# Six of eight attention output tiles: normalised in transposed form through DRAM instead of by transposes and VectorE

## The edit

Of the eight pairs, pairs 0 to 5 (`SENT` = 6) no longer go through TensorE and VectorE's `norm`. SyncE writes `osb` to DRAM, reads the sums back spread over 128 partitions (`den`, 128 x 32) and the value rows packed in 64 partitions (`o_rows`); a period later VectorE takes the reciprocal of `den`, SyncE writes it to DRAM and reads it back repeated 8 times (`rec_rows`), and GpSimd multiplies the two into `attnT`. The transposes of the first three quarters of `attn` and the copies after them are gone. Pairs 6 and 7 stay as they were.

```diff
+    SENT = NG // 2 - 2
...
-                if j == 1 and g > 0 and g % 2 == 0:
-                    next_slot(("out", g // 2 - 1))
+                if j == 1 and g == 2 * (SENT + 1):
+                    next_slot(("out", SENT))
...
+            def send_out(pair):
+                sp.wait_ge(o_saved, pair + 1)
+                sp.dma_start(o_dram[pair], osb[:]).then_inc(o_out, 16)
+            def bring_out(pair):
+                half = P // 2 * (pair % 2)
+                by_row = o_dram[pair].rearrange("(i r) t -> i r t", r=P // G)[:, 0:WIDE].rearrange(
+                    "i (e r) t -> e i r t", e=2)
+                sp.wait_ge(o_out, 16 * (pair + 1))
+                for e in range(2):
+                    sp.dma_start(den[e * P // 2:(e + 1) * P // 2, :],
+                                 by_row[e, :, HD].rearrange("i (c t) -> i c t", c=P // G // 2)).then_inc(den_in, 16)
+                if pair >= 2:
+                    sp.wait_ge(aT_by_pool, pair - 1)
+                for e in range(2):
+                    sp.dma_start(o_rows[half + e * G * HD:half + (e + 1) * G * HD],
+                                 by_row[e, :, 0:HD]).then_inc(o_in[pair % 2], 16)
+            def repeat_rec(pair):
+                half = P // 2 * (pair % 2)
+                sp.wait_ge(rec_done, pair + 1)
+                sp.dma_start(rec_dram[pair].rearrange("h t -> (h t)").rearrange("(p t) -> p t", p=P),
+                             den[:]).then_inc(rec_out, 16)
+                sp.wait_ge(rec_out, 16 * (pair + 1))
+                sp.dma_start(rec_rows[half:half + P // 2], rec_dram[pair].unsqueeze(1).to_broadcast(
+                    [2 * G, HD, T])).then_inc(o_in[pair % 2], 16)
...
 # SyncE, period(g): after load_group(g + 3) and load_shift(g + 1)
+                sent = g // 2 - 1 if g % 2 == 0 and 0 < g // 2 <= SENT else None
+                if sent is not None:
+                    send_out(sent)
                 if g < B_TILES:
                     turn_words(g)
                 ...                      # the load of one expert's weights
+                if sent is not None:
+                    bring_out(sent)
+                if g % 2 and 0 < g // 2 <= SENT:
+                    repeat_rec(g // 2 - 1)
...
 # GpSimd, once its work for the second batch's queries and keys is done
+            def scale_out(pair):
+                half = slice(P // 2 * (pair % 2), P // 2 * (pair % 2 + 1))
+                pool.wait_ge(o_in[pair % 2], 48 * (pair // 2 + 1))
+                nc.gpsimd.tensor_tensor(attnT[pair // 2][half], o_rows[half], rec_rows[half],
+                                        ALU.mult).then_inc(aT_by_pool, 1)
+                pool.wait_ge(aT_by_pool, pair + 1)
...
 # ScalarE, save_o(pair)
+                if 0 < pair <= SENT:
+                    act.wait_ge(o_out, 16 * pair)
...
 # VectorE, period(g)
-                    if j == 1 and g > 0 and g % 2 == 0:
-                        norm(g // 2 - 1, max_pair[slot_no_of["out", g // 2 - 1] % 2][:, 0, :])
+                    if j == 1 and g == 2 * (SENT + 1):
+                        norm(SENT, max_pair[slot_no_of["out", SENT] % 2][:, 0, :])
+                    if j == TB - 1 and g % 2 and 0 < g // 2 <= SENT:
+                        dve.wait_ge(den_in, 32 * (g // 2))
+                        nc.vector.reciprocal(den[:], den[:]).then_inc(rec_done, 1)
...
-            for c in range(DC):
-                dve.wait_ge(aT_done, c + 1)
-                nc.vector.tensor_copy(attnT[c], bank[c][:]).then_inc(aT_by_dve, 1)
...
-            dve.wait_ge(aT_done, 3)
-            nc.vector.tensor_copy(attnT[2], bank[1][:]).then_inc(aT_by_dve, 1)
...
 # TensorE, first_batch(piece)
-                    for c in range(DC):
-                        transpose_attn(c, c)
                 elif piece == 1:
                     pe.wait_ge(wo_scaled, B)
-                    pe.wait_ge(aT_by_dve, DC)
+                    pe.wait_ge(aT_by_pool, TB)
                     wo_product(0, 3)
                 elif piece == 2:
                     pe.wait_ge(cols_saved, 1)
                     wo_product(1, 2)
-                    transpose_attn(2, 1)
...
 # TensorE, period(g)
-                    if j == 1 and g > 0 and g % 2 == 0:
+                    if j == 1 and g == 2 * (SENT + 1):
                         ...              # transpose_o
...
+            pe.wait_ge(aT_by_pool, SENT)
             wo_half(2, X1_BANKS[0], 0)
```

More of the change, by code:

```diff
@@ L58, in adaln_attention_moe_kernel @@
     routed_dram = nc.dram_tensor("routed_scratch", (E * CAP, D + TAGS), F32, kind="Internal").ap()
+    o_dram = nc.dram_tensor("o_scratch", (SENT, P, T), F32, kind="Internal").ap()
+    rec_dram = nc.dram_tensor("rec_scratch", (SENT, 2 * G, T), F32, kind="Internal").ap()
     x1_dram = nc.dram_tensor("x1_scratch", (S, D), F32, kind="Internal").ap()
@@ L166, in adaln_attention_moe_kernel @@
         xn = pbuf[:, 0:S * D // P].rearrange("p (t d) -> p t d", t=NT)
+        o_rows, rec_rows = (attn[:, k].rearrange("p q t -> p (q t)") for k in range(2))
+        den = attn[:, 2, 0, 0:2 * G * T // P]
         hT = attn[:].rearrange("p a b c -> p (a b c)").rearrange("p (c s) -> p c s", c=DC)
@@ L258, in adaln_attention_moe_kernel @@
         w_in = [sem(f"w_in{k}") for k in range(2)]
-        aT_done, aT_by_dve, aT_by_act, wo_done = map(
-            sem, ("aT_done", "aT_by_dve", "aT_by_act", "wo_done"))
+        aT_done, aT_by_pool, aT_by_act, wo_done = map(
+            sem, ("aT_done", "aT_by_pool", "aT_by_act", "wo_done"))
+        o_out, den_in, rec_done, rec_out = map(sem, ("o_out", "den_in", "rec_done", "rec_out"))
+        o_in = [sem(f"o_in{k}") for k in range(2)]
         var2_done, rstd2_done, h2_done, h2T_done, h2T_by_dve, h2T_by_act = map(
@@ L514, in _ @@
             pool.wait_ge(kx_by_pool, 16 * PARTS)
+            def scale_out(pair):
[4 more added lines that the diff above has]
+                pool.wait_ge(aT_by_pool, pair + 1)
+            scale_out(0)
             pool.wait_ge(rows_in, 16)
@@ L526, in _ @@
                 link(nc.gpsimd.tensor_tensor(gate, gate, sign, ALU.mult))
+            scale_out(1)
             pool.wait_ge(wo_in, 32)
@@ L546, in _ @@
                            zeros_row[:].unsqueeze(1).to_broadcast([P, E, D + TAGS])).then_inc(routed_zero, 16)
+            for pair in range(2, SENT):
+                scale_out(pair)
             for b in range(B):
@@ L713, in _ @@
             gate_exps(0)
-            act.wait_ge(aT_done, 4)
+            act.wait_ge(aT_done, 1)
             nc.scalar.copy(attnT[3], bank[0][:]).then_inc(aT_by_act, 1)
@@ L848, in norm @@
                 nc.vector.reciprocal(rden[:], dens).then_inc(rden_done, 1)
-                dve.wait_ge(rden_done, pair + 1)
+                dve.wait_ge(rden_done, pair + 1 - SENT)
                 for e in range(2):
@@ L1296, in first_batch @@
                 if piece == 0:
-                    pe.wait_ge(slot_taken, slot_no_of["out", NG // 2 - 2] + 1)
+                    pe.wait_ge(slot_taken, slot_no_of["out", SENT] + 1)
                     pe.wait_ge(cols_in, 16)
@@ L1309, in first_batch @@
                     wo_product(1, 2)
-                    transpose_attn(2, 1)
                 elif piece == 4:
-                    pe.wait_ge(aT_by_dve, DC + 1)
                     transpose_h2(0)
@@ L1340, in period @@
                         values(g - 1, TB - 1)
-                    if j == 1 and g > 0 and g % 2 == 0:
-                        n = slot_no_of["out", g // 2 - 1]
-                        pe.wait_ge(o_saved, g // 2)
+                    if j == 1 and g == 2 * (SENT + 1):
+                        n = slot_no_of["out", SENT]
+                        pe.wait_ge(o_saved, SENT + 1)
                         pe.wait_ge(slot_taken, n - 1)
```

## What the kernel has to compute

```python
h = _layernorm(x) * (1 + ca) + sa
Q, K, V = h @ Wq.T + bq, h @ Wk.T + bk, h @ Wv.T + bv        # rope on Q and K
scores = einsum('bhqd,bhkd->bhqk', Q, repeat(K, 4)) / sqrt(8)
attn = einsum('bhqk,bhkd->bhqd', softmax(scores), repeat(V, 4))
x = x + ga * (attn as (b, t, 256) @ Wo.T + bo)
h = _layernorm(x) * (1 + cb) + sb
x = x + gb * moe(h)                                          # 8 experts, 128 slots each, gelu
```

## Baseline

| what | value |
|---|---|
| time, median of 3 runs | 312.32 us |
| the profiled execution: time / span of the profile | 312.77 / 311.1 us |
| TensorE busy | 294.2 us, 95% |
| VectorE / ScalarE / GpSimd busy | 219.7 / 167.5 / 99.4 us |
| 136 to 158 us (two periods): TensorE, VectorE, ScalarE busy | 21.93, 20.30, 17.68 us of 22.00 |
| 70 to 92 us: share of the DMA engines busy | 0.89 |
| 136 to 158 us: share of the DMA engines busy | 0.41 |
| TensorE's share of the chain that ended last | 81% |
| a load of 1 MB of weights, issue to landing, median | 5.2 us |

### One profiled run, no edit

The page is one execution under the profiler, slowest core; times in us unless marked ns, Lnnn a source line. Parts: engine busy times, 40 slices in busy tenths (PEclk is TensorE's granted clock), DMA queues, the critical chain, the costliest instruction groups (busy, mean ns, idle before and its releaser), DMA issues.

```text
span 311.1 us, 4754 instructions
## 1 busy us (share of the span) xinstructions
PE 294.2 (95%) x1735; PEld 153.3 (49%) x1735; DVE 219.7 (71%) x359; ACT 167.5 (54%) x327; POOL 99.4 (32%) x116
## 2 busy tenths in 40 slices
PE   7999999999999999999999999999979999999990
PEld 3544233333333333343333343344446799999990
DVE  7688889999989999899999999625786232332321
ACT  1134257877877787777788777866603212111210
POOL 6229600756448996000000000001007722222331
PEclk9999999999999999999999999999999999999998
DMA  7833620267985416724533540373113276011100
GB/s 209 307 88 113 189 71 29 72 177 249 295 240 173 154 52 219 251 59 176 176 100 102 187 140 23 116 232 120 57 41 117 99 221 241 27 32 34 34 31 28
DMA packets 25776, 41.05 MB, mean 132 GB/s; under 512 B 3669, under 2 KB 17269, under 8 KB 25626
## 3 DMA queue, kind: packets, MB, share of 16 engines
q1 hardware_dynamic: 23194, 32.75, 33.3%
q0 software_dynamic: 2560, 8.01, 8.2%
HBM read 29.85 MB, written 10.26 MB: 129 GB/s over the span
## 4 chain that ended last, share of the span: by engine, by line
PE 81%; DVE 9%; DMA 2%; issue 2%; ACT 2%; POOL 1%; SPq 0%; DVEq 0%; POOLq 0%; ACTq 0%
PE bank L1185 19%; PE bank L1213 18%; PE max_pair L1174 10%; PE max_pair L1453 9%; PE bank L1468 9%; DVE sb_negmax L826 4%; PE bank L1073 2%; PE max_pair L1042 2%; DMA sb_experts<-wmod_in 2%; ACT sb_probs L697 1%; PE max_pair L1234 1%; PE bank L1410 1%; PE bank L1096 1%; PE max_pair L1220 1%; DMA sb_qx<-sb_shift_rows 1%
## 5 line engine op out<-in xcount | busy, mean ns | idle before, releaser
L826 DVE TENSOR_REDUCE sb_negmax<-max_pair 128x2 f32<-128x1024 f32 x128 | 151.0, 1219 | 13.9 <-PE max_pair L1174 13.6
L697 ACT ACTIVATE sb_probs<-bank 128x512 f32<-128x512 f32 x256 | 133.7, 603 | 33.4 <-PE bank L1185 33.1
L1185 PE MATMUL bank<-sb_qx,sb_kx 64*128 64x512 f32 x256 | 88.5, 468 | 1.5 <-ACT sb_probs L697 1.1
L1185 PEld LDWEIGHTS bank<-sb_qx,sb_kx 64*128 64x128 f32 x256 | 35.7, 184 | 70.3 <-ACT sb_probs L697 61.5
L1213 PE MATMUL bank<-sb_probs,sb_vx 128*18 128x512 f32 x512 | 67.4, 598 | 0.5
L1174 PE MATMUL max_pair<-sb_kx,sb_qx 62*128 62x512 f32 x256 | 57.3, 433 | 1.0 <-DVE sb_negmax L826 0.8
L552 POOL TENSOR_TENSOR sb_rstd<-sb_rstd,sb_minus_half 128x4 f32<-128x4 f32 x2 | 2.1, 1028 | 109.4 <-DVE sb_rstd L778 109.4
L1174 PEld LDWEIGHTS max_pair<-sb_kx,sb_qx 62*128 62x128 f32 x256 | 24.9, 185 | 17.6 <-issue 6.8
L734 ACT ACTIVATE sb_late<-max_pair 128x512 f32<-128x512 f32 x16 | 9.6, 597 | 41.2 <-PE max_pair L1453 41.2
L1453 PE MATMUL max_pair<-sb_attn,sb_experts 128*128 128x128 f32 x256 | 29.8, 275 | 0.6 <-DVE sb_attn L996 0.6
L1453 PEld LDWEIGHTS max_pair<-sb_attn,sb_experts 128*128 128x128 f32 x256 | 29.5, 192 | 1.0 <-issue 0.7
(11 more groups left out here) (181 smaller groups left out, 252.2 us busy)
## 6 DMA issues: line engine op xcount, KB each, us to landing
sb_experts<-w_in SPq DMA_DIRECT2D x16, 1024.0 KB, 5.2
sb_qx<-qx_scratch SPq DMA_DIRECT2D x30, 128.0 KB, 2.3
qx_scratch<-sb_experts POOLq DMA_DIRECT2D x2, 1024.0 KB, 4.9
sb_kx<-kx_scratch SPq DMA_DIRECT2D x30, 64.0 KB, 2.0
qx_scratch<-sb_experts POOLq DMA_DIRECT2D x3, 512.0 KB, 4.8
routed_scratch<-sb_experts POOLq DMA_DIRECT2D x1, 1040.0 KB, 6.2
sb_probs<-routed_scratch SPq DMA_DIRECT2D x8, 130.0 KB, 2.7
sb_x<-x_in SPq DMA_DIRECT2D x2, 512.0 KB, 4.5
```

Source lines behind the costliest of these rows:

```text
L697: nc.scalar.activation(probs[:, j % 2, i, :], exp_bank[n % 3][:], ACT.Exp, scale=SCALE).then_inc(tile_taken, 1)
L826: nc.vector.tensor_reduce(negmax[:, g % 2, :, i, j], max_pair[n % 2][:], AX_X, ALU.max, negate=True).then_inc(slot_taken, 1)
L1185: nc.tensor.matmul(exp_bank[n % 3][:], kx[rows_h, g % SLOTS, j * P:(j + 1) * P].bitcast(F32R), qx[rows_h, g % SLOTS, i // HALVES, :].bitca ...
```

## On the chip

The edit cost 0.78% of the run time.

| | before | after |
|---|---|---|
| median of 8 runs, us | 312.52 (311.63 to 313.24) | 314.97 (314.04 to 316.04) |
| ratio to before, 95% interval | 1 | 1.0078 (1.0059 to 1.0097) |
| the profiled execution: time / span, us | 312.77 / 311.1 | 314.68 / 312.9 |

The kernel became 0.8% slower; the forecast was 1.5% faster. Ratios here compare undisturbed runs alone, and "mean granted clock" is TensorE's over one execution as a share of 2.4 GHz.

The account below looks back on a forecast made before the run. The prediction took TensorE to set the pace where the change acts, with VectorE near. Its sum was 312.3 - 3.2 (transposes in six periods) - 1.4 (twelve transposes near the end) = 307.7 us, range 305.5 to 311.5 us.

Parts of the forecast that it names:

- step on what was added: Added work on SyncE's queue, DMA and idle GpSimd: row shift issued about 1 us later, still landing some 2 us before use.
- the tight place: Start of each even period: SyncE waits about 2.5 us for the reciprocals' write before issuing the group's loads and row shift.
- The reciprocals' round trips at even periods: SyncE's wait for the reciprocals' write at each even period's start: about 2.5 us, delaying the row shift about 1 us.
- The strongest way to the other side: Round trips queue behind 1 MB weight loads: SyncE slips 3 us more, TensorE waits about 1.5 us in six pairs, 316.7 us.
- The transposes in six periods: Four transposes and the wait for VectorE's product leave TensorE in six periods: 6 x 0.54 us, 3.2 us saved.
- The twelve transposes near the end: Near attention's end, twelve transposes dropped, 1.09 and 0.60 us of TensorE: first counted in full, second half, 1.4 us saved.

## Afterwards

### Why the prediction was wrong

The kernel became 0.8% slower (314.97 for 312.52 us) because of one late transfer. In the profiled execution TensorE stood 3.58 us for the row shift of group 4, where it had stood 0.36 us, and then worked at the lower clock, which cost 2.02 us more. That outweighed the transposes saved. Two terms of the forecast's sum were nearly right; its step on what was added was wrong.

A few words for what follows: the row shift is a pair of 8 KB transfers that TensorE needs at the start of each period, counted from 0. The mark of a period is TensorE's transpose of the negated maxima, once in each. A transfer flies from the end of its last issue to its first use by a waiting engine.

**The late row shift.** The prediction said that the row shift would be issued "about 1 us later than before" and "still lands some 2 us before its use", and it looked for the tight place at the start of each even period, where SyncE waits for the reciprocals' write. This step failed in place and in size. The place is the end of period 2, where SyncE also has eight issues for turned rows and 1 MB of weights. The shift was issued 2.2 us later and ready 2.9 us later (89.14 for 86.20 us). There was no slack to eat: before the change TensorE already waited 0.36 us for that same transfer, a wait in the profile that I did not use. Counted from TensorE's mark of period 3, in us:

| kernel | shift issued | flight | usable | TensorE waited |
|---|---|---|---|---|
| before the change | 3.87 | 2.41 | 6.28 | 0.36 |
| changed | 6.36 | 3.12 | 9.48 | 3.58 |
| changed, the first pair's four reads a period later | 4.04 | 3.69 | 7.73 | 1.82 |
| changed, its write of the output tile later as well | 3.89 | 2.41 | 6.30 | 0.41 |
| changed, 1 MB of weights moved out of period 2 | 4.89 | 1.35 | 6.24 | 0.33 |
| before, with four small reads added | 4.74 | 1.35 | 6.09 | 0.18 |

TensorE arrives 5.9 us after the mark in each of them. The change made the shift 3.20 us later: 2.49 us by its issue and 0.71 us by its flight. Against the kernel before, the step from the mark of period 3 to that of period 4 lost 4.73 us: these 3.20 us, 2.02 us by the clock, less 0.49 us saved.

Neither the late issue nor the long flight makes the whole wait. The reads moved away left the flight of 3.7 us with the write and the weights ahead, and a wait of 1.8 us; the kernel was then level with the one before (0.9984). The other way round, the issue of the changed kernel with the shortest flight seen would have been usable after 6.36 + 1.35 = 7.7 us, a wait of 1.8 us too (an estimate; no run has this pair). With the 1 MB of weights moved away and the reads left where they are, the flight was 1.35 us and the issue 1.5 us earlier, so both shrank; the kernel took 311.3 us (ratio 0.9951). The same move in the kernel before brought nothing (0.9998). How the flight is lengthened, by bytes ahead in SyncE's own queue or by others on the same DMA engines (GpSimd, for one, starts a write of 1 MB at 75 us with and without the change), no run separates. The Trainium skill, "DMA: Bandwidth & Descriptors", section "Queues, rings and completion order", says that each engine consumes the descriptors of one ring in order. The traces agree with that in so far as the flight shortened from 3.1 to about 1.35 us once the 1 MB ahead of it was gone. They don't prove it: in the kernel before with four reads added the flight was 1.35 us with the 1 MB still ahead.

**The lower clock.** The prediction had no term for it. After the 3.58 us without a matmul the granted clock was 0.5 (1.2 GHz) in the slice at 86 to 94 us. With TensorE kept busy by dummy matmuls in the wait the clock stayed at 1.00 and the same piece of work, from TensorE's first instruction after the wait to the mark, took 4.86 us instead of 6.88; three further variants at full clock there took 4.86 us too. The Trainium skill, "TensorE: Matmul & The Clock Gate", section "What's actually happening", names the same two levels, 1.2 and 2.4 GHz. In the kernel whose first pair was moved wholly into the next period, the four runs with the lower mean clock (0.982 to 0.985) are 2 to 6.5 us slower than the other six (0.992 to 0.996).

**The reciprocals' round trips at even periods** were the place where the prediction looked for trouble, and they brought little: SyncE's waits for these writes sum to 14.2 us over six pairs, near the 2.5 us each of the prediction, and the step from period 10 to 11, for one, shows nothing of it (10.60 us, against 10.57 before). One step, from period 8 to 9, lost 0.5 us to a late row shift, after a single such wait of 5.0 us. The strongest way to the other side named the queueing behind weights, but priced it at 1.5 us in each of six pairs; it was one wait of 3.6 us and the clock.

**The transposes in six periods**: forecast 3.2 us, measured 0.49 us a pair, 2.9 us. That is a step of 2.88 us in the place of 3.36, where the forecast had 2.82. The term nearly holds in each quiet step. With the weights moved, the changed kernel got from the first mark to the last in 164.21 us, against 167.19 before, and that 2.98 us matches the term is partly luck: one step, from period 5 to 6, saved 1.3 us (12.04 to 10.73 us), as in every trace with the change, and a late row shift cost 0.9 us from period 8 to 9. The kernel before has two waits of TensorE for VectorE's maxima in that step, 0.40 and 0.17 us, which the changed one has not; whether they account for it all is not shown. The prediction had no term for this relief.

**The twelve transposes near the end**: forecast 1.4 us. From the last mark to a group of 16 matmuls at 243 us, ahead of the experts, TensorE took 40.21 us instead of 41.28, so 1.07 us were saved. Then 0.9 us of it were given back. GpSimd sends the tokens' routes to DRAM by eight indirect writes; after the last of them the program waits until they land and reads them back, and this chain of GpSimd and DMA does not get shorter. The timelines show it, before and after:

```profile
247.12 0.97 POOL L566 DMA_INDIRECT routed_scratch<-sb_experts,sb_slot_i  x1 [0.30 <-issue]
...
249.35 3.66 SPq L438 DMA_DIRECT2D sb_probs<-routed_scratch  x8
```

```profile
247.99 0.97 POOL L622 DMA_INDIRECT routed_scratch<-sb_experts,sb_slot_i  x1 [0.30 <-issue]
...
251.06 3.65 SPq L482 DMA_DIRECT2D sb_probs<-routed_scratch  x8
```

From the last issue to SyncE's going on it is 2.2 us before the change, in all three traces without it, and 3.1 us after. In the four other traces with the change it was 2.3, 2.7, 3.2 and 3.3 us. Why it varies is open, and so is the last microsecond: the changed kernel with its weights moved gained 2.5 us in its profiled execution (span 308.6 us), but only 1.5 us in the median.

### What to carry to other kernels

Work that is moved off a busy engine onto DMA lands in someone's queue; lay the issuing engine's program out in time (issue slots and bytes in flight) at its fullest stretch, not at a typical one, and look there for a transfer that is waited for already, however briefly. A wait of a few tenths says that the slack is zero, and the next delay is paid in full: here 3.20 us of lateness became 3.22 us of waiting. A single idle stretch of 3.6 us on TensorE cost another 2 us through the clock, so one late pair of 8 KB transfers outweighed the savings of six pairs at half a microsecond each.

### What the runs showed of the hardware

- The same pair of 8 KB transfers (the row shift of group 4) was ready 1.35, 2.4, 3.1 and 3.7 us after its last issue ended, depending on what was in flight. The issue itself stretches too: SyncE's eight issues of turned rows (32 KB each) in period 2 took between 4.96 and 6.45 us from one trace to the next.
- Idle for 3.58 us and for 2.97 us, TensorE came back at the lower clock level (after 3.58 us its eight products with the values took 1.91 us for 1.05); idle for 1.82 us it did not.
- The clock also fell without such a gap: in two of the eight traces it was 0.50 at 48 to 50 us, at a cost of 1.2 us, after 8 us in which TensorE was busy for 7.4 us and waited at most 0.37 us at a time. The other traces did the same work at 1.00.
- A float32 matmul of the identity by the identity, 512 columns wide, shows as two records 0.45 us apart (seven matmuls, 14 records, 6.28 us), so a filling counted by the records is twice as long as meant. The score matmuls of the same width, which read their operands as float32r, show as one record each.
